# A sandwich layer (scan attention and quantized FFN): an earlier, wider spread of the weights' preparation, x tiles among W_out's loads, fill matmuls and reordered FFN and tail work

## What was changed

The four spans and `NBO` and `SUMB` move: the sums of w1 are spread over tiles 3 to 12 (before 3 to 16), those of w2 over 12 to 36 (16 to 40), the roundings of w1 over 14 to 38 (18 to 42), of w2 over 38 to 60 (42 to 60); the totals are taken in blocks 3 and 9 (4 and 10), and ScalarE evicts from tile 36 (40). In the start, the load of x tile 5 is issued after the fourth chunk of W_out has landed and those of tiles 6 and 7 after the seventh (before: all three after the eighth), and the weight loads for the sums wait for tile 7. TensorE runs 24 matmuls on a tile of ones before the first transposes and 3 behind each of the first four tiles' transposes. VectorE takes the statistics of tile 4 behind scan 2 (before: behind scan 4). In blocks from 10 on, one rounding goes between the scans, one behind them, and the last one into the next block, finally into the FFN's start. In the FFN the second rounding pass of tile 1 and the centring of two tiles come later in ScalarE's order. In the tail, the last tile's statistics begin with the half that is ready first, and `out(NT - 2)` on VectorE waits for the last tile's scale factors.

```diff
@@ -43,7 +43,7 @@
 
-    ABS1, ABS2, TERN1, TERN2 = (3, 16), (16, 40), (18, 42), (42, 60)
+    ABS1, ABS2, TERN1, TERN2 = (3, 12), (12, 36), (14, 38), (38, 60)
 
@@ -78,7 +78,7 @@
                      + [(spread(c, TERN1) - 3.5, 1, c) for c in range(NCH)])
-    NBO = 40
+    NBO = 36
     FLIGHT = 3
@@ -87,12 +87,14 @@
         slot = min(free, key=lambda i: (last_use.get(i, -1), i))
+        if c == NCH - 1:
+            slot = NS2 - 1
         tern2_slot.append(slot)
...
         last_use[slot] = c
-    SUMB = (4, 10)
+    SUMB = (3, 9)
 
@@ -387,10 +389,12 @@
             load_x(TPB)
+            g.wait_ge(wo_ld[3], 16)
+            load_x(TPB + 1)
             stats1(TPB)
-            g.wait_ge(wo_ld[DT - 1], 16)
-            for t in range(1, TPB):
-                load_x(TPB + t)
+            g.wait_ge(wo_ld[DT - 2], 16)
+            load_x(TPB + 2)
+            load_x(TPB + 3)
             for b in range(NBLK - 1):
@@ -600,6 +604,7 @@
 
+            s.wait_ge(x_ld[3], 16)
             for n, (when, kind, c) in enumerate(w_loads):
@@ -747,9 +752,16 @@
 
+            def fill(n):
+                for _ in range(n):
+                    t.matmul(psu[1][:, 0:128], ones[:], ones[:], start=True, stop=True)
+
+            t.wait_ge(s_cst, 1)
+            fill(24)
             t.wait_ge(id_ld, 16)
...
                 transposes(tt)
+                fill(3)
             for b in range(NBLK):
@@ -973,10 +985,10 @@
             w_in_copy(7)
-            for k in range(2, 5):
+            scan(0, 2)
+            stats1(TPB)
+            for k in range(3, 6):
                 scan(0, k)
-            stats1(TPB)
-            scan(0, 5)
             w_out_copy(0)
@@ -991,6 +1003,7 @@
             attn_out(3)
+            todo = []
             for b in range(1, NBLK - 1):
@@ -999,18 +1012,27 @@
                                     axis=AX.X, op=ALU.add).then_inc(s_red)
-                todo = [q for tt in range(TPB) for q in tern_chunks(TPB * b + tt)]
+                todo += [q for tt in range(TPB) for q in tern_chunks(TPB * b + tt)]
+                late = TPB * b >= NBO and b not in SUMB
                 for k in range(3):
...
                     scan(b, k)
-                stats1(n1 + 2)
+                if late:
+                    ternaries(todo[:1])
+                    todo = todo[1:]
+                else:
+                    stats1(n1 + 2)
                 scan(b, 5)
...
                 scan(b, 7)
+                if late:
+                    stats1(n1 + 2)
+                    ternaries(todo[:1])
+                    todo = todo[1:]
                 stats1(n1 + 3)
@@ -1019,11 +1041,13 @@
                     ternaries(rest[q[3]:])
+                    todo = []
                     if b + 2 < NBLK:
...
                 else:
-                    ternaries(todo)
+                    ternaries(todo[:-1])
+                    todo = todo[-1:]
                     if b + 2 < NBLK:
@@ -1170,11 +1194,17 @@
                     lo, hi = (P1, P3) if i == 0 else (P2, P5)
-                v.wait_ge(s_w2, 7 * p + 6 + i)
+                if t < NT - 1:
+                    v.wait_ge(s_w2, 7 * p + 6 + i)
                 if i == 1 and p >= 1:
                     v.wait_ge(s_c22, p)
-                v.bn_stats(bnf[:, o:o + 6], lo)
-                v.bn_stats(bnf[:, o + 6:o + 12], hi).then_inc(s_bnf)
+                if t == NT - 1:
+                    v.bn_stats(bnf[:, o + 6:o + 12], hi)
+                    v.wait_ge(s_w2, 7 * NP)
+                    v.bn_stats(bnf[:, o:o + 6], lo).then_inc(s_bnf)
+                else:
+                    v.bn_stats(bnf[:, o:o + 6], lo)
+                    v.bn_stats(bnf[:, o + 6:o + 12], hi).then_inc(s_bnf)
                 v.wait_ge(s_bnf, t + 1)
@@ -1240,6 +1270,7 @@
             quant3(1)
+            ternaries(todo)
             resid(2)
@@ -1356,6 +1387,7 @@
             stats_f(NT - 1)
+            v.wait_ge(s_rsf, NP + 1)
             out(NT - 2)
@@ -1450,11 +1482,11 @@
                 if b == 0:
-                    w_out_copy(1)
+                    ln1(n1)
                 gamma_u(b, 7)
                 if b == 0:
+                    w_out_copy(1)
                     w_out_copy(3)
-                    ln1(n1)
                     w_out_copy(5)
@@ -1575,23 +1607,27 @@
             gelu(1, 3)
-            round4(1, 0)
             for p in range(1, NP - 1):
...
                 if p == 1:
+                    round4(1, 0)
+                gelu(cur, 1)
+                if p == 1:
                     round4(1, 1)
-                gelu(cur, 1)
                 if p >= 2:
...
                 gelu(cur, 3)
-                centre(nxt)
+                if p >= 2:
+                    centre(nxt)
                 gelu(cur + 1, 0)
+                if p == 1:
+                    centre(nxt)
                 gelu(cur + 1, 1)
```

## What the kernel has to compute

```python
# x: (32, 2048, 1024); W_in, W_out: (1024, 1024); w1: (4096, 1024); w2: (1024, 4096)
def attn(x):                                  # L0_attn
    u = einsum('bld,ed->ble', x, W_in) + b_in
    h_t = exp(lambda_log) * h_(t-1) + gamma * u_t        # along the sequence
    return einsum('bld,ed->ble', h, W_out) + b_out + x

def quant_weight(w):
    s = clip(mean(abs(w)), EPS, None)
    return clip(round(w / s), -1, 1) * s                 # -1, 0 or 1, times s

def quant_act(x):
    scale = 127 / clip(max(abs(x), axis=-1), EPS, None)
    return clip(round(x * scale), -128, 127) / scale

def ffn(x):
    h = gelu(bitlinear(x, w1))                # bitlinear: quant_act(x) @ quant_weight(w).T
    return bitlinear(h, w2)

x = x + layernorm(attn(layernorm(x)))
x = x + layernorm(ffn(layernorm(x)))
```

## Baseline

| what | value |
|---|---|
| time, median of 3 runs | 2281.3 us (2262.72 to 2284.32) |
| profiled execution, its own time | 2263.56 us |
| profiled execution, span of its slowest core | 2262.0 us |
| spans of the eight cores | 2248.2 to 2262.0 us |
| TensorE matmul busy | 2203.1 us, 97% |
| VectorE, ScalarE, GpSimd busy | 1697.4, 1165.5, 597.2 us |
| first 40th to fourth 40th of the span, mean DMA busy tenths | 9, 7, 8, 8 |

### Profiler output for the unedited kernel

The page is one execution under the profiler, slowest core; times in us unless marked ns, Lnnn a source line. Parts: engine busy times, 40 slices in busy tenths (PEclk is TensorE's granted clock), DMA queues, the critical chain, the costliest instruction groups (busy, mean ns, idle before and its releaser), DMA issues.

```text
span 2262.0 us, 33591 instructions; the slowest of 8 cores (2248.2 to 2262.0 us)
## 1 busy us (share of the span) xinstructions
PE 2203.1 (97%) x10260; PEld 1199.4 (53%) x10260; DVE 1697.4 (75%) x2408; ACT 1165.5 (52%) x1119; POOL 597.2 (26%) x1117
## 2 busy tenths in 40 slices
PE   5999999998899999999999999999999999999997
PEld 4888887887444444444444444444444444444443
DVE  5568998888898777777777777777777777777753
ACT  4786666554634444455544454444555444544452
POOL 2233333333212222222222222222222223232201
PEclk8999999999999999999999999999999999999999
DMA  9788896764444444444455544545555666555432
GB/s 290 229 277 285 291 307 231 270 212 170 131 94 112 103 115 109 115 119 112 104 111 123 120 103 103 121 103 133 142 134 134 138 138 134 121 122 139 113 84 66
DMA packets 404850, 342.55 MB, mean 151 GB/s; under 512 B 341824, under 2 KB 341952, under 8 KB 404672
## 3 DMA queue, kind: packets, MB, share of 16 engines
q1 hardware_dynamic: 356144, 164.66, 32.8%
q0 software_dynamic: 39024, 142.10, 20.7%
q10 hardware_dynamic: 9504, 33.64, 3.7%
HBM read 189.35 MB, written 67.11 MB: 113 GB/s over the span
## 4 chain that ended last, share of the span: by engine, by line
PE 85%; DVE 5%; DMA 4%; issue 3%; ACT 1%; POOL 1%; DVEq 0%; ACTq 0%; SPq 0%; POOLq 0%
PE psh L787 38%; PE psB L796 18%; PE psA L796 14%; PE psu L763 7%; PE psa L744 6%; PE pst L729 2%; DMA wst<-w2T 1%; PE psh L796 1%; DVE yT L901 1%; DMA xr<-x 1%; DVE tw L1195 1%; DMA aoscr<-ao 1%; DMA wi_stg<-w1T 1%; DMA stg<-w2T 1%; ACT gu L1391 0%
## 5 line engine op out<-in xcount | busy, mean ns | idle before, releaser
L787 PE MATMUL psh<-w1q,qdT 128*128 128x512 fp8e4 x4096 | 891.1, 379 | 9.1 <-DMA qdT<-q 5.4
L787 PEld LDWEIGHTS psh<-w1q,qdT 128*128 128x128 f16 x4096 | 400.8, 98 | 494.6 <-issue 13.1
L1503 ACT ACTIVATE hb<-psh,zerov,g 128x1024 f32<-128x1024 f32 x256 | 308.1, 1204 | 491.2 <-PE psh L787 491.2
L1095 DVE TENSOR_REDUCE mxh<-hb 128x1 f32<-128x1024 f32 x256 | 304.8, 1211 | 12.0 <-ACT hb L1503 9.3
L1510 ACT ACTIVATE hb<-hb,magic,a 128x2048 f16<-128x2048 f32 x128 | 267.5, 2091 | 39.8 <-DVE a L1115 36.9
L763 PE MATMUL psu<-lnT,winTr 128*128 128x512 f32 x1024 | 244.4, 398 | 10.3 <-ACT gu L1391 9.3
L744 PE MATMUL psa<-woutTr,yT 128*128 128x512 f32 x1024 | 251.8, 399 | 0.8 <-DVE yT L901 0.8
L796 PE MATMUL psA<-w2q,a 128*128 128x512 fp8e4 x1024 | 231.1, 379 | 0.0
L763 PEld LDWEIGHTS psu<-lnT,winTr 128*128 128x128 f32 x1024 | 195.9, 192 | 55.5 <-issue 14.4
L796 PE MATMUL psB<-tw,a 128*128 128x512 fp8e4 x960 | 217.0, 379 | 0.0
L744 PEld LDWEIGHTS psa<-woutTr,yT 128*128 128x128 f32 x1024 | 190.0, 190 | 38.4 <-issue 1.6
(11 more groups left out here) (137 smaller groups left out, 2758.9 us busy)
## 6 DMA issues: line engine op xcount, KB each, us to landing
aoscr<-ao ACTq DMA_DIRECT2D x64, 512.0 KB, 10.5
y<-R POOLq DMA_DIRECT2D x63, 512.0 KB, 5.7
ab<-aoscr POOLq DMA_DIRECT2D x62, 512.0 KB, 5.3
R<-x POOLq DMA_DIRECT2D x62, 512.0 KB, 5.7
xr<-x POOLq DMA_DIRECT2D x60, 512.0 KB, 13.3
stg<-w1T SPq DMA_DIRECT2D x47, 512.0 KB, 8.5
stg<-w2T SPq DMA_DIRECT2D x30, 512.0 KB, 7.2
ab<-b_out POOLq DMA_DIRECT2D x24, 512.0 KB, 8.1
```

What stands on the lines that cost most here:

```text
L787: mm = t.matmul(psh[q % 2][:, 512 * hf:512 * (hf + 1)], qdT3[ta % 2][:, j, :], w1q3[:, j, 1024 * c + 512 * hf:1024 * c + 512 * (hf + 1)], ...
L1095: v.tensor_reduce(mxh[:, m + c:m + c + 1], hb[t % 2][:, 1024 * c:1024 * (c + 1)], axis=AX.X, op=ALU.max, apply_absolute_value=True).then_i ...
L1503: a.activation(hb[t % 2][:, 1024 * c:1024 * (c + 1)], psh[q % 2][:], AF.Gelu, bias=zerov[:], scale=g3[:, t % 4:t % 4 + 1]).then_inc(s_gel)
```

## On the chip

New time over old: 1.0143, so slower.

The changed kernel takes 2311.84 us (median; 2294.47 to 2541.55, 5 runs) against 2279.38 us before (2262.72 to 2284.32, 5 runs): a ratio of 1.0143, 95% interval 1.0077 to 1.0208. It is slower by 1.4%. The ratio leaves out two of the five executions, of 2360.30 and 2541.55 us, in which the four cores of one die had a mean clock of 0.93 and 0.89. The profiled execution took 2311.32 us, its slowest core (core 6) 2309.8 us.

A forecast was written before the change was run, and what follows sets the result against it. TensorE, busy 97% of the span, was taken as the bound, leaving idle time and slow clock to win: 10 + 7 + 1 - 4 = 14 us, from 2263.56 to 2250 us; median put at 2264 us, range 2243 to 2283 us.

The forecast's parts named there:

- term for late sums that hold up the gamma step: Blocks 1 to 3: 14 chunks per block instead of 10, ScalarE at 32.1 us; late sums delay TensorE, costing 4 us.
- The prediction's own way to the other side: ScalarE waits in order for late chunks, blocks 1 to 3 stretch by 8 us each, 2288 us; slower by over 1%: 0.06.
- fewer roundings per block on VectorE as a relief: Five to six roundings per block instead of seven, and four evictions fewer, relieve VectorE; part of the FFN change's 7 us.
- The change to the FFN: From 500 to 580 us, where TensorE idles 2.7, 2.3 and 3.5 us: 7 us of idle time and clock won.
- The start: First blocks: earlier tile 5, shorter wait for tile 4, higher clock in W_in matmuls and transposes, less fill cost; 10 us won.
- the clock in the 64 W_in matmuls: At the start, 16.66 us against 14.5 later; with slower transposes this is the lower clock, and 3 us should return.
- 7 us forecast for the wait before tile 5: At the start, x load among W_out chunks makes tile 5 ready when the product before it ends, winning 7 us.
- The tail: End of the kernel: the changed order gives 1 us.

## Afterwards

### Why the prediction was wrong

The prediction was 2264 us, with a gain of 14 us on a core at its usual clock; measured was a loss of 1.4%, 31.3 us between the mean of the six cores of the changed kernel with a clock near 0.99 and that of all eight before. The main cause is two losses that do not depend on each other: the denser loads and sums of the weights' chunks (those of w1 in 9 tiles instead of 13, and w2's sums and w1's roundings 4 tiles earlier behind them) stretch blocks 1 to 3 by 19.1 us, and the new order of VectorE's work in the blocks from 10 on stretches blocks 10 to 14 by 18.1 us net. With the spread alone put back, blocks 1 to 3 took 100.7 us (before 98.2); with the order alone, blocks 10 to 14 took 162.9 us (before 167.2). With both put back and the rest of the change kept, a core's mean span is 2254.8 us, that of before 2255.3 us.

**Sums of w1: right mechanism, size wrong by five times.** The prediction's term for late sums that hold up the gamma step had ScalarE at 32.1 of 33 us per block and "the loads to more than they moved", and took 4 us for blocks 1 to 3, which lost 19.1 us. The bytes were never divided by the rate. A block before moves 10 chunks, 4 x tiles and 4 stores of 0.524 MB, 9.4 MB, which in 32.6 us is 289 GB/s, and the profile had 282 GB/s at a busy share of 0.90 in block 2: there was little room left. With 14 chunks it is 11.5 MB, which a 32.6 us block would need at 354 GB/s; measured was less, and 11.5 MB at 284 GB/s, the mean of the changed kernel from 64 to 185 us, is 40.6 us. Core 5 of the profiled execution had blocks of 37.5, 42.0 and 41.8 us. They moved 10.5, 11.3 and 12.6 MB, so 11.5 MB is right as their mean; the third has fewer sums, but loads for w2 and for the roundings. ScalarE was busy for only 28.0, 31.3 and 26.0 us of them. The Trainium skill, in "DMA: Bandwidth & Descriptors", section "Bandwidth", puts a core's share at about 358 GB/s when both cores of an HBM pair stream; by it the 354 GB/s would just have fitted, but here the three blocks got 270 to 302 GB/s, and the measurement decides. The prediction's own way to the other side, chunks that the saturated DMA engines bring late, named this with 8 us a block and 2288 us, but slower by over 1% had a chance of only 0.06. Bytes are a limit, not the only one. With the loads of w1 halved the three blocks took 110.9 us instead of 117 to 119 us, with ScalarE's sums halved 116.6 us, with both halved 104.1 us; before 98.2 us. With the halved loads the DMA engines were busy for only 0.69 and 0.70 of blocks 1 and 2, and block 2 of core 5 still took 37.9 us; what holds it there, the order of the queues, three loads in flight or the buffers, stays open. Starting the loads earlier, without their wait for x tile 7, changed nothing (118.7 us).

**The order of the late blocks: not priced at all.** The prediction counted fewer roundings per block on VectorE as a relief, and put the new order of VectorE's work in these blocks at nothing; it passed over where the statistics of the third x tile went: from in front of scan 5 to behind scan 7, so that three scans and a rounding, about 6 us, now come first (3 x 1.28 and 0.75 + 1.28 us). ScalarE's order did not move with them. It has the third tile's normalization in front of the copy of the second tile's transposes, so in the profiled execution (core 5) ScalarE stood up to 5.4 us at the former, and TensorE waited up to 2.2 us for the latter, 11.5 us over the five blocks; behind that wait the clock was lower (0.87 from 445 to 458 us), a W_out product took 5.18 us where others take 3.9, and a block took 37.2 us instead of 32.6. With only this order put back, blocks 10 to 14 fell from 185.3 to 162.9 us, and ScalarE's wait for the normalization's scale from 47.2 to 13.2 us. That the statistics' place does it, and not the rounding between the scans, is read from the trace; the two were put back together.

**The change to the FFN: 7 us forecast, 8 us there, and lost.** The forecast was that fewer roundings per block shorten the last blocks. With only the new order put back and the spread kept, blocks 10 to 14 are 4.3 us and block 15 is 4.0 us shorter than before, since fewer roundings per block leave VectorE time. In the changed kernel only block 15's 4.3 us can be seen; the rest lies under the 22.4 us of the order. The shorter block 15 is no proof of the spread, as with the spread of before and the new order of the late blocks it took 35.2 us too; only with both put back is it 40.8 us.

**The start: 10 us forecast, 7.6 us measured.** The steps came as forecast: tile 5's transposes began 6.9 us earlier, and the clock in the 64 W_in matmuls was 1.00 and not 0.88, so that they took 14.78 us and not 16.66. Which share the earlier load, the fill matmuls and the new places of the statistics and of the normalization have was not tried. But tile 5 was not ready when the product before it ended; 3.94 us of the wait stayed. Of the 7 us forecast for the wait before tile 5, 2.9 us came.

**The FFN's first pairs: not in the sum, 3.1 us lost.** The changed kernel's third pair begins after a wait for its transposed tile of 5.69 us, and its 128 W1 matmuls run longer than before; TensorE of core 5, start, length, count and idle time before, changed kernel, then before:

```profile
696.60 29.68 PE L799 MATMUL psh<-w1q,qdT 128*128 128x512 fp8e4 x128 [5.69 <-DMA qdT<-q]
```

```profile
669.95 27.79 PE L787 MATMUL psh<-w1q,qdT 128*128 128x512 fp8e4 x128 [1.90 <-DMA qdT<-q]
```

The loss is there whatever else was put back (2.7 us with both the spread and the late order back), and it would fit the later centring and rounding in ScalarE's FFN order; no kernel tried that order alone.

**The tail: 1 us of gain forecast, the stretch behind the third FFN pair 2.0 us longer.** The arithmetic did what was meant: from TensorE's last matmul to VectorE's last addition it was 7.6 us, and is 6.2 us. Before, GpSimd's step L483 took 1.20 us while VectorE added beside it; the same step (now L487) takes 0.26 us. But the second last tile's addition now comes after it, and with it that tile's store. GpSimd's step, VectorE and the issues of the stores on core 5, changed kernel:

```profile
2279.79 0.26 POOL L487 TENSOR_SCALAR vef<-mvf,gsq 128x1 f32<-128x1 f32 x1 [0.17 <-POOL mAf L483]
...
2281.83 1.23 DVE L1215 TENSOR_TENSOR R<-t,R 128x1024 f32<-128x1024 f32 x1 [2.60 <-POOL B L497]
2282.97 1.29 DVE L1221 TENSOR_TENSOR R<-hb,R 128x512 f32<-128x512 f32 x2
2283.62 0.64 POOL L526 DMA_DIRECT2D y<-R  x1 [1.96 <-DVE R L1215]
2283.75 0.93 SPq L717 DMA_DIRECT2D y<-R  x2
```

and before:

```profile
2251.74 1.22 DVE L1185 TENSOR_TENSOR R<-t,R 128x1024 f32<-128x1024 f32 x1 [0.39 <-ACT t L1534]
2251.90 1.20 POOL L483 TENSOR_SCALAR vef<-mvf,gsq 128x1 f32<-128x1 f32 x1 [0.17 <-POOL mAf L479]
...
2254.82 0.64 POOL L522 DMA_DIRECT2D y<-R  x1
...
2255.74 1.36 DVE L1191 TENSOR_TENSOR R<-hb,R 128x512 f32<-128x512 f32 x2 [2.77 <-ACT hb L1542]
2256.52 1.00 SPq L712 DMA_DIRECT2D y<-R  x2
```

Before, the last 512 KB store is issued 1.7 us ahead of the first of the two half stores; after, 0.1 us ahead. GpSimd issues it 5.3 us behind the end of TensorE's last matmul in the kernel before and 5.5 us in the changed one, and from issue to landing it takes 3.1 and 4.0 us. What ends the span in both kernels is GpSimd's DRAIN behind that landing, over at 2261.8 of 2262.0 us and at 2292.3 of 2292.5 us; line, engine, count, ns (minimum, median, maximum) and start, first before, then after:

```profile
L98 POOLq DRAIN  x1: 3736/3736/3736, 2258.0 to 2258.0; - x1
L100 POOLq DRAIN  x1: 4552/4552/4552, 2287.7 to 2287.7; - x1
```

So the 2.0 us are some 0.2 us of later issue, 0.9 us of a longer store beside the two others, and 0.8 us of a longer DRAIN. The DRAIN took 3.74 us too where the spread was put back, alone or with the order, and 4.55 us where it was not, and the stretch behind the third pair was then 1540.2 and 1541.0 us; why it goes with the spread is open. The longer store is read from the two traces and was not tried by itself.

### What to carry to other kernels

Before work is packed more densely, divide the bytes of the shortest repeated stage by its time, with everything else that moves there, and compare with the rate that the profile shows at a busy share near 0.9: 354 GB/s asked where 282 GB/s at 0.90 stood was the warning in one line. When an operation is moved on one engine, find who takes its result in the other engines' orders and what stands behind that place: a strictly ordered engine that waits for the moved result holds up work of other tiles, here 4.6 us a block. And when halving one cost gives less than expected and halving another nothing, halve both before naming a cause.

### What the runs showed of the hardware

Cores 6 and 7 of the profiled execution of the changed kernel had a clock that is neither full nor half. Core 6, in stretches; the columns are the busy time of TensorE, its weight loads, VectorE, ScalarE and GpSimd with counts, then the clock, the DMA share and GB/s:

```profile
120.00:200.00 80.00, 76.69 (x317) 64.15 (x316) 45.74 (x58) 51.71 (x76) 17.24 (x32) 0.79 0.89 273
200.00:260.00 60.00, 60.00 (x261) 50.79 (x260) 48.92 (x56) 35.22 (x49) 19.23 (x28) 0.81 0.64 198
...
280.00:290.00 10.00, 10.00 (x54) 8.38 (x53) 8.97 (x11) 6.94 (x11) 5.42 (x8) 1.00 0.88 267
```

From 200 to 260 us TensorE is busy throughout and granted 0.81 all the time; blocks 4 and 5 took 37.8 us there and not 32.6, and at 280 us the clock is whole again. These cores ended 17 and 15 us behind core 5, and in seven executions of the kernel before, cores at 0.978 to 0.982 took 2267.9 to 2284.3 us where cores at 0.99 or more took 2247.6 to 2264.8 us. The Trainium skill, in "TensorE: Matmul & The Clock Gate", section "Seeing it yourself", tells of a limiter that takes a whole die to 13/16 of the clock once three of its cores run dense matmuls. The level agrees with the 0.81; that it comes whenever three cores are dense does not: in the profiled execution before, all eight cores ran the same work at a mean of 0.990 to 0.994, and in this one two cores of a die were limited and the two others were not.
